# Two-layer transformer: half of the first layer's keys placed by ScalarE and the rest by DMA, and four experts' rows of the second layer spread by TensorE

**Profile.** One profiled execution on the slowest core, in us unless ns is written; L12 is line 12 of the kernel. 1 busy time (PEld: TensorE's weight loads), 2 busy tenths in 40 slices (PEclk: granted clock), 3 DMA queues, 4 the chain that ended last, 5 costly groups with the idle time before them and its releaser, 6 DMA issues.

```text
span 182.8 us, 4053 instructions; the slowest of 8 cores (179.5 to 182.8 us)
## 1 busy us (share of the span) xinstructions
PE 169.3 (93%) x1260; PEld 128.9 (71%) x1260; DVE 114.8 (63%) x356; ACT 118.7 (65%) x257; POOL 45.4 (25%) x87
## 2 busy tenths in 40 slices
PE   7669869999999999898999899999999999999992
PEld 3358638958677667585567687897786889689751
DVE  7319756627998795636559678899392895006133
ACT  7993998795546708778177423892894829594921
POOL 5200000475973211420107503900000000004011
PEclk9969995559999999999999999999999999999998
DMA  6870008994000000000469349100000000000001
GB/s 162 204 267 4 2 7 242 135 379 167 0 5 2 0 0 4 0 4 15 104 90 145 84 25 170 42 0 0 4 2 4 0 0 4 0 0 4 0 5 57
DMA packets 6420, 10.68 MB, mean 58 GB/s; under 512 B 744, under 2 KB 4344, under 8 KB 6144
## 3 DMA queue, kind: packets, MB, share of 16 engines
q1 hardware_dynamic: 6256, 10.29, 24.1%
q10 hardware_dynamic: 144, 0.13, 0.2%
HBM read 9.20 MB, written 0.29 MB: 52 GB/s over the span
## 4 chain that ended last, share of the span: by engine, by line
PE 78%; ACT 11%; DVE 5%; issue 3%; POOL 1%; ACTq 0%; DVEq 0%
PE bank L758 15%; PE bank L742 15%; PE bank L776 13%; PE bank L835 8%; PE bank L826 5%; PE bank L818 4%; ACT k_heads L897 4%; PE bank L694 4%; ACT k_heads L890 3%; PE warm_ps L687 3%; PE bank L785 2%; DVE row_max L1123 2%; PE bank L750 2%; PE bank L704 2%; PE bank L723 1%
## 5 line engine op out<-in xcount | busy, mean ns | idle before, releaser
L920 ACT ACTIVATE probs<-bank 128x512 f32<-128x512 f32 (+1 forms) x112 | 55.5, 575 | 16.2 <-PE bank L758 11.9
L1123 DVE TENSOR_REDUCE row_max<-bank 128x1 f32<-128x512 f32 x64 | 40.2, 683 | 23.7 <-PE bank L742 23.4
L742 PE MATMUL bank<-k_heads,q_rows 128*128 128x512 f32 (+3 forms) x128 | 45.3, 425 | 2.2 <-ACT q_rows L874 1.7
L758 PE MATMUL bank<-q_maxed,k_heads 128*128 128x256 f32 x224 | 44.6, 314 | 0.0
L758 PEld LDWEIGHTS bank<-q_maxed,k_heads 128*128 128x128 f32 x224 | 35.4, 198 | 7.6 <-issue 4.9
L1120 DVE CUSTOM_DVE_ANT_0 bank<-bank,in_second_s 128x256 f32<-128x256 f32 (+1 forms) x64 | 29.6, 519 | 7.1 <-PE bank L742 7.1
L742 PEld LDWEIGHTS bank<-k_heads,q_rows 128*128 128x128 f32 x128 | 23.6, 210 | 6.4 <-issue 2.9
L776 PE MATMUL bank<-probs,v_ext 128*32 128x256 f32 (+1 forms) x448 | 25.8, 373 | 0.9 <-POOL probs L1207 0.8
L1198 POOL CAST max_part<-row_max 128x8 fp32r<-128x8 f32 x16 | 3.2, 198 | 91.0 <-DVE row_max L1123 54.3
L1215 POOL TENSOR_TENSOR spread<-xnT,spread 128x256 f32<-128x256 f32 (+1 forms) x24 | 21.3, 917 | 7.4 <-DMA spread<-expert_rows 7.4
L776 PEld LDWEIGHTS bank<-probs,v_ext 128*32 128x32 f32 x448 | 14.2, 111 | 10.4 <-POOL probs L1207 1.8
(11 more groups left out here) (122 smaller groups left out, 191.0 us busy)
## 6 DMA issues: line engine op xcount, KB each, us to landing
spread<-expert_rows SPq DMA_DIRECT2D x8, 256.0 KB, 6.1
in_w_s<-in_w SPq DMA_DIRECT2D x2, 1024.0 KB, 12.2
spread<-expert_rows SPq DMA_DIRECT2D x16, 128.0 KB, 6.4
in_second_s<-in_second SPq DMA_DIRECT2D x1, 645.5 KB, 10.0
in_rope_s<-in_rope SPq DMA_DIRECT2D x1, 512.0 KB, 6.9
in_expert_s<-in_expert SPq DMA_DIRECT2D x1, 512.0 KB, 10.9
k_heads<-k_rows SPq DMA_DIRECT2D x4, 128.0 KB, 2.7
k_heads<-k_rows SPq DMA_DIRECT2D x4, 96.0 KB, 2.8
```

The source lines that it names most:

```text
L742: mm = pe.matmul(bank[:, c:c + n], q_rows[:, g, P * qb:P * qb + P], k_heads[:, g, m, 0:n], start=True, stop=True)
L758: mm = pe.matmul(bank[:, c:c + queries(t, q0)], k_heads[:, g, m, P * kb:P * kb + P], q_maxed[:, g, q0:HCOLS * (t + 1)], start=True, stop=True)
L920: nc.scalar.activation(probs_of(l, g, t)[:, i, m, 0:n], W.bank(step)[:, 0:n], ACT.Exp, scale=1.0 / SQRT_DK)\
L1123: ins = dve.tensor_reduce(most, scores, AX.X, ALU.max)
```

**Timings so far.**

| what | value |
|---|---|
| time, median of 3 runs | 184.17 us |
| profiled execution: its own time | 184.57 us |
| profiled execution: span of the slowest core (core 1) | 182.8 us |
| spans of all cores | 179.5 (core 3) to 182.8 us |
| mean granted TensorE clock, core 1; core 3 | 0.949; 0.976 |
| busy, share of the span: PE; DVE; ACT; POOL | 93%; 63%; 65%; 25% |
| chain that ended last: PE; ACT; DVE; issue | 78%; 11%; 5%; 3% |

**Reference program.**

```python
xn = _layernorm(x)
s = _L0_attn_ref(xn, ...)        # 16 heads of 8, rotary positions, causal softmax, then Wo
g = _silu(_L0_ffn_ref(xn, ...))  # xn + one expert of 8 per token (argmax), 128x128 each
x = x + s * g
xn = _layernorm(x)
s = _L1_attn_ref(xn, ...)        # 16 heads, biases, no mask, slope_h * (key - query) added to the scores
g = _silu(_L1_ffn_ref(xn, ...))  # top 2 of 8 experts, relu(x W1) W2 with 256 hidden, weighted sum
x = x + s * g
```

**Patch.** In layer 0, `placed_at_once` holds only for groups 0 and 1 of the first half; the other six (group, half) pairs are copied once into `k_rows` and moved by DMA, four transfers for each half, as layer 1 does. In layer 1, for the first half and experts 0 to 3, TensorE spreads the expert's row over 128 partitions with a product of a broadcast identity column and `ohT`, and VectorE multiplies it out of PSUM with the input; the transfer and GpSimd's multiplication of these four go. The scheduler's constants and ranks are different, a term for the longest path behind a step is subtracted from each rank, the gap that calls for dummy products is 0.336 instead of 0.482, and the most PSUM banks a kind may hold are S 2, T 3, W 4, O 4, Y 4 instead of 3, 3, 4, 3, 2.

```diff
+NEAR = 4
 def placed_at_once(l, n, g, t):
-    return n == "k" and (l == 0 or (g, t) == (0, 1))
+    return n == "k" and ((t == 0 and g < 2) if l == 0 else (g, t) == (0, 1))
+def moved_groups(l, t):
+    return [g for g in range(GROUPS) if not placed_at_once(l, "k", g, t)]
+def spread_near(l, t, e):
+    return (l, t) == (1, 0) and e < NEAR
...
-WARM_GAP = 0.482
+WARM_GAP = 0.336
...
-SLACK = {PE: 0.0, ACT_E: 0.15, DVE: 0.0, POOL: 0.18, SP: 0.0}
-STICK = 0.0
+SLACK = {PE: 0.0, ACT_E: 0.124, DVE: 0.037, POOL: 0.005, SP: 0.0}
+STICK = 1.17
...
-    return todo, freed
+    return {task: (us, needs, rank - RANK["path"] * level[task]) for task, (us, needs, rank) in todo.items()}, freed
...
-MOST = {"S": 3, "T": 3, "W": 4, "O": 3, "Y": 2}
+MOST = {"S": 2, "T": 3, "W": 4, "O": 4, "Y": 4}
...
                 if kind == "kz":
...
+                    c, moved = cols_of(t), moved_groups(l, t)
+                    sp.wait_ge(*W.emptied(last_of(ACT_E, [("sel", l, "k", g, t) for g in moved])))
+                    if l == 0:
+                        sp.wait_ge(*heads_zeroed.at(last_of(ACT_E, [("zero", 0, g, i) for g in moved for i in range(2)])))
+                    else:
...
                     for m in range(MEMBERS):
                         rows = slice(ROWS * m, ROWS * m + ROWS)
-                        sp.dma_start(k_heads[rows, moved[0]:, m, c].bitcast(F32), k_rows[rows, moved[0]:, c].bitcast(F32)).then_inc(k_moved[t], 16)
+                        sp.dma_start(k_heads[rows, moved[0]:, m, c].bitcast(F32), k_rows[rows, moved[0]:, c].bitcast(F32)).then_inc(k_moved[l][t], 16)
...
+                elif kind == "near":
+                    t, e = step[2:]
+                    pe.wait_ge(*W.emptied(("ohT", l, t)))
+                    W.take(pe, step)
+                    pe.matmul(bank[:, 0:HCOLS], ident[0:E, e:e + 1].to_broadcast([E, P]), ohT[l][:, cols_of(t)], start=True, stop=True)\
+                      .then_inc(full, 1)
...
+                elif kind == "near":
...
+                    dve.wait_ge(*W.filled(step))
+                    dve.tensor_tensor(spread[e][:, c], xnT[l][:, c], W.bank(step)[:, 0:HCOLS], ALU.mult).then_inc(W.free_sem(step), 1)
```

More of the change, by code:

```diff
@@ L110 @@
           "expert0": 14.0, "w1": 45.0, "w2": 50.0}
+ACT_FROM = 2.7
 XE_FROM = 0.475
@@ L114 @@
 SHARE_OP = 12
-WARM_GAP = 0.482
+WARM_GAP = 0.336
 WARM_COLUMNS = 384
 WARM_FROM, WARM_PRODUCT, COLD_PRODUCT = 1.2, 0.163, 0.3
-SLACK = {PE: 0.0, ACT_E: 0.15, DVE: 0.0, POOL: 0.18, SP: 0.0}
-STICK = 0.0
+SLACK = {PE: 0.0, ACT_E: 0.124, DVE: 0.037, POOL: 0.005, SP: 0.0}
+STICK = 1.17
 RANK = {
[5 rows of a table removed]
-    "y1": (0.83, 19.88), "hid": -17.31, "slopes": 80.33, "gating": (-86.82, 71.35), "tail": (42.12, 133.44),
-    "reader": (-64.97, 4.7), "piece": 46.18, "kz": 76.48, "later": 5.75, "zero": 78.69, "ones": (-148.68, 149.79),
[5 rows of a table added]
+    "y1": (3.21, 0.76), "hid": -30.29, "slopes": 65.26, "gating": (-163.6, 130.71), "tail": (3.08, 285.72),
+    "reader": (-97.52, 75.71), "piece": 29.87, "kz": (-14.0, 270.2), "path": 57.86, "near": 13.44,
+    "near_each": -2.38, "later": -12.92, "zero": 11.96, "ones": (-180.39, 195.95),
 }
@@ L144, in work @@
         for i in range(2):
-            add(("zero", 0, g, i), RANK["zero"] + 2 * g + i, [], (ACT_E, 1.03))
+            add(("zero", 0, g, i), RANK["zero"] + 2 * g + i, [ACT_FROM], (ACT_E, 1.03))
     for l in LAYERS:
@@ L185, in work @@
             for e in range(E):
+                if spread_near(l, t, e):
+                    add(("near", l, t, e), b + piece + RANK["near"] + RANK["near_each"] * e, [(("ohT", l, t), ACT_E), (("y0", 0, e), PE)],
+                        (PE, 0.43), (DVE, 0.42))
+                    continue
                 add(("bc", l, t, e), b + piece + RANK["bc"][l] + 0.01 * e, [(("ohT", l, t), ACT_E)] + ([(("y0", 0, e), PE)] if l else []),
-                    (SP, 2.9 if e == 0 else 0.47), (QUEUE, 5.2))
+                    (SP, 2.9 if e == (NEAR if spread_near(l, t, 0) else 0) else 0.47), (QUEUE, 5.2))
                 add(("xe", l, t, e), b + piece + RANK["xe"][l] + RANK["xe_each"][l] * e,
@@ L200, in work @@
                     step, r = ("h", l, *chunk(at)), b + piece + RANK["h"][0] + RANK["h"][1] * n
-                    add(step, r, [(("xe", l, t, n // NF), POOL), "w1"] + ([(("h", l, *chunk(at - 1)), PE)] if n else []), (PE, 0.43))
+                    add(step, r, [(("near", l, t, n // NF), DVE) if spread_near(l, t, n // NF) else (("xe", l, t, n // NF), POOL), "w1"] + ([(("h", l, *chunk(at - 1)), PE)] if n else []), (PE, 0.43))
                     add(step, r + RANK["hid"], [(step, PE)] + ([(("y1", l, *chunk(at - HID)), PE)] if at >= HID else []), (ACT_E, 0.385))
@@ L221, in work @@
                         (PE, 0.32 if (l, n) == (1, "k") else 0.215),
-                        (reader, each + (MEMBERS - 1) * (each - OVERLAP[reader]) if split else each), reader=r + soon)
+                        (reader, MEMBERS * each + OVERLAP[reader] if split else each), reader=r + soon)
                     needs = todo[("sel", l, n, g, t), reader][1]
@@ L226, in work @@
                                  [(("zero", 0, g, i), ACT_E) for i in range(2)]
-                    elif n == "q" and l == 1:
+                    elif n == "k" and l == 1:
+                        needs.append((("kz", 0, t), QUEUE))
+                    elif l == 1:
                         needs.append((("mT", 0, g, t), DVE))
[L229 to L233, removed]
+            moved = moved_groups(l, t)
+            read = [(("st", 0, g, 1, i, m), PE) for g in moved for i in range(len(T_PARTS[0][1])) for m in range(MEMBERS)] if l else \
+                   [(("zero", 0, g, i), ACT_E) for g in moved for i in range(2)]
+            add(("kz", l, t), b + piece + RANK["kz"][l], [(("sel", l, "k", g, t), ACT_E) for g in moved] + read,
+                (SP, 0.7 * MEMBERS), (QUEUE, 2.3))
         before = {"s": None, "st": None, "pv": None}
@@ L293, in work @@
             freed["wo", l, t] = ("gated", l, t), DVE
-    return todo, freed
+    users, left, level = {}, {}, {}
+    for task, (_, needs, _) in todo.items():
+        left.setdefault(task, 0)
+        for n in needs:
+            if isinstance(n, tuple):
+                users.setdefault(task, []).append(n)
+                left[n] = left.get(n, 0) + 1
+    ends = [task for task in todo if not left[task]]
+    while ends:
+        task = ends.pop()
+        below = level.get(task, 0.0) + todo[task][0]
+        level[task] = below
+        for n in users.get(task, []):
+            level[n] = max(level.get(n, 0.0), below)
+            left[n] -= 1
+            if not left[n]:
+                ends.append(n)
+    return {task: (us, needs, rank - RANK["path"] * level[task]) for task, (us, needs, rank) in todo.items()}, freed
 KIND = {"s": "S", "st": "T", "O": "O", "Y": "Y",
-        **{k: "W" for k in ("xnT", "proj", "gate", "v", "ohT", "sel", "mT", "oT", "onT", "wo", "h", "gT")}}
+        **{k: "W" for k in ("xnT", "proj", "gate", "v", "ohT", "sel", "mT", "oT", "onT", "wo", "h", "gT", "near")}}
 BANKS = 7
-MOST = {"S": 3, "T": 3, "W": 4, "O": 3, "Y": 2}
+MOST = {"S": 2, "T": 3, "W": 4, "O": 4, "Y": 4}
 def holder(step):
@@ L314, in row_group @@
 def row_group(step):
-    return step[3] if step[0] == "sel" else None
+    return step[3] if step[0] == "sel" else 0 if step[0] == "near" else None
 def form_of(step):
-    return 1 if step[0] == "sel" else 2 if step[0] == "pv" else 0
+    return 1 if step[0] in ("sel", "near") else 2 if step[0] == "pv" else 0
 def list_schedule():
@@ L590, in two_layer_kernel @@
         rows_stored = {(l, t): ctx.enter_context(nc.semaphore(f"rows_stored{l}_{t}")) for l in LAYERS for t in PIECES[l]}
-        k_moved = [ctx.enter_context(nc.semaphore(f"k_moved{t}")) for t in HALVES]
+        k_moved = [[ctx.enter_context(nc.semaphore(f"k_moved{l}_{t}")) for t in HALVES] for l in LAYERS]
         out_stored = ctx.enter_context(nc.semaphore("out_stored"))
@@ L600, in two_layer_kernel @@
         gate_exp = sig(ACT_E, "gate_exp", ("gate2",))
-        spread_in = {(l, t, e): ctx.enter_context(nc.semaphore(f"spread_in{l}_{t}_{e}")) for l in LAYERS for t in PIECES[l] for e in range(E)}
+        spread_in = {(l, t, e): ctx.enter_context(nc.semaphore(f"spread_in{l}_{t}_{e}")) for l in LAYERS for t in PIECES[l] for e in range(E)
+                     if not spread_near(l, t, e)}
         heads_zeroed = sig(ACT_E, "heads_zeroed", ("zero",))
@@ L643, in _ @@
                     t = step[2]
[L644 to L648, removed]
+                    c, moved = cols_of(t), moved_groups(l, t)
[3 more added lines that the diff above has]
+                    else:
+                        for g in moved:
+                            sp.wait_ge(*W.filled(last_of(PE, [("st", 0, g, 1, i, m) for i in range(len(T_PARTS[0][1])) for m in range(MEMBERS)])))
                     for m in range(MEMBERS):
```

(15 more changed lines are left out.)

**Estimate beforehand.** ScalarE was taken to pace layer 0 in the first 30 us, and TensorE to bound the kernel from about 28 us to 170 us; 184.2 - 3.0 (hole) - 0.7 (clock) + 0.1 (layer 1) = 180.6 us, between 176.2 and 184.9 us.

**After the run.** Change in run time: -3.2%.

The changed kernel takes 178.31 us against 184.15 us before. The ratio is 0.9679, with a 95% interval of 0.9656 to 0.9701, so it is 3.2% or about 5.9 us faster. The forecast was 180.6 us, between 176.2 and 184.9 us. One execution in five of the changed kernel took 194.25 us, with six cores at a granted clock of 0.82 to 0.84, and such executions are left out of every ratio here.

A forecast was written before the change was run, and what follows sets the result against it.

The forecast's parts named there:

- ScalarE sets the pace of the first 30 us: Layer 0: until about 27 us the chain of waits runs through ScalarE's key copies; a copy releases the scores at 27.56 us.
- The net relief: Layer 0: 24 head copies, 11.2 us, leave ScalarE and six whole-group copies, 2.8 us, come in; about 8.4 us net.
- About 3 us from the hole in TensorE's work ahead of the second group's scores: Layer 0, before 27.56 us: 2.60 us dummy products plus 1.66 us idle, less about 1.3 us for transfers; gain near 3 us.
- 0.7 us from the clock: Granted clock, at 0.50 from 28 to 40 us, may rise earlier; a fifth of core 3's 3.3 us lead, 0.7 us gain.
- Layer 1's half is worth -0.1 us: Layer 1: four spread products cost TensorE 1.6 us, of which 1.5 us fills dummy or idle time; net loss 0.1 us.
- The reordering of everything else is worth zero, give or take 2 us: Rest of the kernel: the new order of all other steps neither gains nor loses, give or take 2 us.
- The way to the slower side, moved keys behind the broadcasts: Layer 0: moved keys queue with 256 KB broadcasts, groups 2 and 3 wait 4 us, clock stays low; 186 us; slower 0.19.

**Why the prediction was right, and where it missed.**

The forecast was a gain of 3.6 us, and 5.9 us were measured. The main cause of the gain is the relief of ScalarE in layer 0 by the moved keys, in an order of steps built round the transfers. ScalarE was busy for 20.65 of the 24 us from 20 to 44 us and is now busy for 12.12 us; layer 0 ends 8.3 us earlier in the median core. With only the keys given back to ScalarE the changed kernel took 185.39 us in its own order, and 186.24 us when its scheduler ordered the steps anew with the same ranks, against 178.31 us with the moves and 184.15 us before. Neither half of the cause works alone: the same moves in the old order took 192.88 us. Two gaps stay. The changed kernel was not run without its near experts (the four experts of layer 1 whose rows TensorE spreads), and ranks sought for keys that ScalarE places, with the rest of the change in, were not tried.

**ScalarE sets the pace of the first 30 us: right.** The prediction read this from TensorE waiting at 27.56 us, behind 15 dummy products, for a copy by ScalarE. The copy that came last was one of queries (`q_rows`), and it stood on ScalarE behind twelve key copies:

```profile
20.77 3.83 ACT L890 ACTIVATE k_heads<-bank,in_rows_s 32x256 fp32r<-32x256 f32 x8
24.61 0.57 ACT L906 COPY ohT<-bank 8x512 f32<-8x512 f32 x1
25.21 1.90 ACT L890 ACTIVATE k_heads<-bank,in_rows_s 32x256 fp32r<-32x256 f32 x4
27.14 0.65 ACT L874 CAST q_rows<-bank 128x256 fp32r<-128x256 f32 x2
```

The net relief was put at 8.4 us; the windows show 20.65 - 12.12 = 8.5 us. From 28 to 44 us ScalarE was still busy for 12.94 of 16 us before the change, but TensorE, at a granted clock of 0.59, was busy for all 16 of them, so that stretch had two limits at once (both numbers of the slowest core).

**About 3 us from the hole in TensorE's work ahead of the second group's scores: mis-sized.** These scores did start 2.4 us earlier, 25.12 for 27.56 us, but layer 0 as a whole gave 8.3 us in the median core and 5.4 us in the slowest. The prediction stopped counting at the first released score. The copies behind it (the second half's keys among them) held up more scores later on, as ScalarE's progress shows: of the 22.0 us of exponentials of layer 0, 18.4 us lay between 20 and 75 us before and 22.0 us after. The sum missed another part: ScalarE now turns to the layer's first input after five of eight zeroing steps, where it did all eight first, so TensorE's first projection starts at 9.76 instead of 10.80 us.

**0.7 us from the clock: the clock rose by more than was counted, but it is not the cause by itself.** The granted clock from 28 to 44 us rose from 0.68 to 1.00 in the median core. Raising it to 0.79 in the kernel before, by ten dummy products in the hole, gave only 0.8 us. And the changed kernel with the copies back on ScalarE and its steps ordered anew had a mean clock of 0.981 to 0.999 and took 186.24 us; its layer 0 had done 18.4 us of exponentials by 75 us, no more than the kernel before at its lower clock. In its slowest core TensorE ran 87 dummy products, 20.8 us, against 61, 13.8 us, with the moves. All this fits with low clock and late copies standing side by side: taking one away leaves the other, and the moves took both. The Trainium skill, "TensorE: Matmul & The Clock Gate", Part 1, says that activity releases the throttle; the trace agrees, 1.00 through that stretch in the kernel that filled its holes with dummy products. It is no sign that work gets done.

**Layer 1's half is worth -0.1 us: not contradicted, and not measured by itself.** From the end of layer 0 to the end the median core takes 99.1 us against 98.3 us, with the near experts and the new order together. The four spread products cost about 2 us by the profile's group of lines, not 1.6:

```profile
L862 PE MATMUL bank<-ohT,ident 8*128 8x256 f32 x8 | 2.0, 387 | 0.0
```

The experts' early start fills the stretch between the layers (18.5 us instead of 12.1), and what follows it is 5.6 us shorter, so little comes of it in sum. With the old ranks and no other part of the change the near experts made the kernel slower, 195.00 us.

**The reordering of everything else is worth zero, give or take 2 us: this step failed.** Both parts with the old ranks and the old model, in an order whose layer 0 was made without knowing of the moves, took 202.75 us. That is 24.4 us more than in the new order. Alone with the old ranks the moves lost 8.5 us and the near experts 10.6 us. That the forecast came out inside its range is in part luck: it priced the gain of the parts as if their steps already stood in the right places, put nothing down for the loss in a wrong order or for the gain that a right one enables, and sized the rest too small.

**The way to the slower side, moved keys behind the broadcasts, is real.** It was priced at a wait of 4 us and a time of 186 us. With the moves in the old order, the second half's transfers behind all eight broadcasts, TensorE waited 7.31 us for them and the kernel took 192.88 us. The place in the queue was not all of it: with those transfers behind the first broadcast only, and the old order otherwise nearly kept, the wait for the keys was gone and the kernel still took 189.81 us, as GpSimd and then TensorE waited on the later broadcasts. The changed kernel sends them behind the first broadcast too; there they took 3.8 to 4.7 us to land and TensorE did not wait for them. In its slowest core TensorE waits 1.6 us for a GpSimd product of a broadcast row; the profile's list of waits has it as

```profile
PE bank L856 <- POOL spread L1268: 1.6, 1, 1.6
```

This wait, the lower clock behind it, and first scores that start 1.6 us later are what the traces show between the slowest core and the fastest.

The Trainium skill, "DMA: Bandwidth & Descriptors", Queues, rings and completion order, says that on each DMA engine descriptors are consumed in ring order; the trace agrees, with 8.2 to 10.6 us to land for the four key transfers issued right behind eight broadcasts, and 2.0 to 2.2 us for the four issued ahead of them. The size, 128 KB against 64 KB, does not explain it: layer 1's key transfers of 128 KB took 2.7 us in the kernel before.

**What to carry to other kernels.**

Where a busy engine's copies are moved to a DMA queue, look first at what else goes through that queue and who is behind it: the same moves cost 8.5 us in the old order, 5.8 us there with an earlier place in the queue, and were worth 7.1 to 7.9 us in an order built for them. Cost a change to a statically ordered kernel together with its order; the parts tried alone in the old order, at 192.88 and 195.00 us, say little of the 178.31 us of the whole. And read a busy engine beside its dummy work: a full clock and a TensorE without gaps can still mean that ScalarE sets the pace.

**What the runs showed that was not expected.**

Two losses in one kernel nearly added up: 4.5% for the moves and 5.7% for the near experts, each with the old ranks, and 9.8% for both. They sit in different layers: with both, layer 0 ends 8.1 us later than before in the median core, and the rest takes 10.7 us more. Cores that run the same program part early and stay apart: in the changed kernel four cores start their first scores at 18.3 us and end at 171.6 to 173.3 us, the other four start at 19.6 to 19.9 us and end at 174.7 to 176.5 us.
